# Order and queues of the first transfers, and where GpSimd's masks and bias addition stand

### What is the reference?

```python
# x: (32, 256, 256); ctx_1024: (32, 77, 256); all float32
x = x + xattn0(layernorm(x), ctx)     # 16 heads of 16, keys and values from the 77 context rows
x = x + ffn0(layernorm(x))            # ternary weights, int8-like activations, depthwise conv, SiLU
x = x + xattn1(layernorm(x), ctx, ctx)
x = x + moe(layernorm(x))             # 16 experts, 4 taken of 2 groups, and one shared expert

def xattn(q_in, kv, Wq, bq, Wk, bk, Wv, bv, Wo, bo):
    q, k, v = heads(q_in @ Wq.T + bq), heads(kv @ Wk.T + bk), heads(kv @ Wv.T + bv)
    return merge(softmax(q @ k.T / 4) @ v) @ Wo.T + bo

def weight_quant(w):                  # of both ffn weights, 1024 x 256 each
    scale = 1.0 / clip(mean(abs(w)), 1e-5)
    return clip(round(w * scale), -1, 1) / scale
```

### Which lines change?

All edits act on the first transfers and on four places of the programs:

- Two queues. ScalarE issues the first stream's context, key weights, identity, bias columns, value weights and value bias; SyncE issues the first stream's input in two halves, the query weights, the head mask, the second stream's context and input, the row mask, `bo` and the output weights.
- The bias table `att_brow` is loaded in parts with a semaphore each: 77 of 128 rows of the value bias, and `bo`, per layer. The second layer's parts are loaded later.
- The feed-forward weights are issued by ScalarE behind the first stream's `xn`, with a semaphore for each of the four pieces.
- VectorE takes its statistics by halves of the input. The bfloat16 identity is made behind the second stream's value addition. ScalarE runs one small activation ahead of its programs.
- GpSimd adds `bo` behind `vals` (step `pt` 0, 0) instead of behind `rstd`.
- `TURNS` is another string for all five engines, over the whole kernel.

```diff
@@ TURNS @@
-    "sp": "00011010001100111000000110010111001111101110010110000110011",
+    "sp": "01010100011100000000111010101001011100110111001110111001100",
...
@@ -423,24 +428,21 @@
...
-            sp.dma_start(streams[0].xin[:], streams[0].x_dram).then_inc(streams[0].x_in, 16)
-            sp.dma_start(streams[0].ctxT[:], streams[0].ctx_dram).then_inc(streams[0].ctx_in, 16)
-            sp.dma_start(att_w[:, 0, 1], dram["att_w"][:, 0, 1]).then_inc(att_in[0, 1], 16)
-            sp.dma_start(ident[:], dram["ident"]).then_inc(ident_in, 16)
-            sp.dma_start(att_w[:, 0, 2], dram["att_w"][:, 0, 2]).then_inc(att_in[0, 2], 16)
-            for name, tile in (("att_bcol", att_bcol), ("att_brow", att_brow)):
-                sp.dma_start(tile[:], dram[name]).then_inc(bias_in, 16)
+            def load_x(st, half):
+                rows = slice(half * T // 2, (half + 1) * T // 2)
+                sp.dma_start(st.xin[:, rows, :], st.x_dram[:, rows, :]).then_inc(st.x_in[half], 16)
+
+            load_x(streams[0], 0)
+            load_x(streams[0], 1)
             sp.dma_start(att_w[:, 0, 0], dram["att_w"][:, 0, 0]).then_inc(att_in[0, 0], 16)
-            for name, tile in (("headmask", headmask), ("rowmask", rowmask)):
-                sp.dma_start(tile[:], dram[name]).then_inc(mask_in, 16)
+            sp.dma_start(headmask[:], dram["headmask"]).then_inc(headmask_in, 16)
             for st in streams[1:]:
-                sp.dma_start(st.xin[:], st.x_dram).then_inc(st.x_in, 16)
                 sp.dma_start(st.ctxT[:], st.ctx_dram).then_inc(st.ctx_in, 16)
+                load_x(st, 0)
+                load_x(st, 1)
+            sp.dma_start(rowmask[:], dram["rowmask"]).then_inc(rowmask_in, 16)
+            sp.dma_start(att_brow[:, 0, 1], dram["att_brow"][:, 0, 1]).then_inc(bo_in[0], 16)
             sp.dma_start(att_w[:, 0, 3], dram["att_w"][:, 0, 3]).then_inc(att_in[0, 3], 16)
-            for i in range(FF_PIECES):
-                sp.dma_start(raw_ff[i], dram["ff_w1" if i < FF_PIECES // 2 else "ff_w2"][:, ff_columns(i)]).then_inc(ff_in, 16)
-            for name, tile in (("conv_w", conv_w), ("conv_b", conv_b)):
...
@@ -463,6 +465,8 @@
...
                         for i in range(4):
                             sp.dma_start(att_w[:, 1, i], dram["att_w"][:, 1, i]).then_inc(att_in[1, i], 16)
+                        sp.dma_start(att_brow[0:CTX, 1, 0], dram["att_brow"][0:CTX, 1, 0]).then_inc(bv_in[1], 16)
+                        sp.dma_start(att_brow[:, 1, 1], dram["att_brow"][:, 1, 1]).then_inc(bo_in[1], 16)
                         for name, tile in (("gate_w", gate_w), ("gate_b", gate_b), ("tri_g", tri_g)):
                             sp.dma_start(tile[:], dram[name]).then_inc(gate_in, 16)
                     elif s == ("ln", 1):
@@ -752,9 +757,24 @@
...
+            act.dma_start(streams[0].ctxT[:], streams[0].ctx_dram).then_inc(streams[0].ctx_in, 16)
+            act.dma_start(att_w[:, 0, 1], dram["att_w"][:, 0, 1]).then_inc(att_in[0, 1], 16)
+            act.dma_start(ident[:], dram["ident"]).then_inc(ident_in, 16)
+            act.dma_start(att_bcol[:], dram["att_bcol"]).then_inc(bcol_in, 16)
+            act.dma_start(att_w[:, 0, 2], dram["att_w"][:, 0, 2]).then_inc(att_in[0, 2], 16)
+            act.dma_start(att_brow[0:CTX, 0, 0], dram["att_brow"][0:CTX, 0, 0]).then_inc(bv_in[0], 16)
+            act.wait_ge(dve_setup, 1)
+            nc.scalar.activation(warm[:], neg_half[:], ACT.Identity, scale=1.0).then_inc(act_warm, 1)
+
...
+            def load_ffn():
+                for i in range(FF_PIECES):
+                    act.dma_start(raw_ff[i], dram["ff_w1" if i < FF_PIECES // 2 else "ff_w2"][:, ff_columns(i)]).then_inc(ff_in[i], 16)
+                for name, tile in (("conv_w", conv_w), ("conv_b", conv_b)):
+                    act.dma_start(tile[:], dram[name]).then_inc(conv_in, 16)
...
@@ -796,7 +816,7 @@
                             act.wait_ge(st.kblk_ready, l * NB * KD)
                         else:
-                            act.wait_ge(bias_in, N_BIAS)
+                            act.wait_ge(bcol_in, 16)
                         act.wait_ge(st.bank_full["C"], st.filled("C", s))
                         for o in range(KD):
                             a = nc.scalar.activation(st.kT[:, o, :], bank["C"][:, o * 256:o * 256 + CK], ACT.Identity,
...
@@ -808,11 +828,14 @@
                         ln = LN_INDEX[s]
                         src = st.xin if s == ("ln", 0) else st.xr
                         if s == ("ln", 0):
-                            act.wait_ge(st.x_in, 16)
+                            for half in range(2):
+                                act.wait_ge(st.x_in[half], 16)
                         act.wait_ge(st.rstd_ready, 2 * (ln + 1))
                         for t in range(T):
                             nc.scalar.activation(st.xn[:, t, :], src[:, t, :], ACT.Identity, bias=st.shift[:, t:t + 1],
                                                  scale=st.rstd[:, t:t + 1]).then_inc(st.xn_ready, 1)
+                        if s == ("ln", 0) and st is streams[0]:
+                            load_ffn()
                     elif what == "oT":
                         yield
                         half = slice(2 * s[2] * P, (2 * s[2] + 2) * P)
...
@@ -970,7 +993,7 @@
                 i = s[1]
                 if i < FF_PIECES:
-                    dve.wait_ge(ff_in, 16 * FF_PIECES)
+                    dve.wait_ge(ff_in[i], 16)
                     nc.vector.tensor_reduce(wsum[:, i:i + 1], raw_ff[i], AX, ALU.add, apply_absolute_value=True).then_inc(wsum_ready, 1)
                 elif i == FF_PIECES:
                     for j, b in enumerate("AB"):
...
@@ -1043,13 +1066,11 @@
...
-            nc.vector.memset(ones[:], 1.0)
+            nc.vector.memset(ones[:], 1.0).then_inc(dve_setup, 1)
             for st in streams:
                 nc.vector.memset(st.v_rows[:], 0.0)
                 nc.vector.memset(st.cand[:, :, E:], BIG)
                 nc.vector.memset(st.top4[:, :, TOPK:], BIG)
-            dve.wait_ge(ident_in, 16)
-            nc.vector.tensor_copy(ident_b[:], ident[:]).then_inc(dve_setup, 1)
...
@@ -1057,28 +1078,32 @@
                     if what in ("ln", "lnf", "mln"):
                         yield
                         if s == ("ln", 0):
-                            dve.wait_ge(st.x_in, 16)
-                            tile_stats(st, st.xin, range(T))
+                            for half in range(2):
+                                dve.wait_ge(st.x_in[half], 16)
+                                tile_stats(st, st.xin, range(half * T // 2, (half + 1) * T // 2))
                             yield
                         yield from layernorm_stats(st)
                     elif what == "vals":
                         yield
                         l = s[1]
                         if l == 0:
-                            dve.wait_ge(mask_in, N_MASK)
-                            dve.wait_ge(bias_in, N_BIAS)
+                            dve.wait_ge(rowmask_in, N_ROWMASK)
                             for b in range(NB):
                                 st.links.mark(nc.vector.tensor_copy(st.vals[:, b, :, :, HD], rowmask[:]))
                         else:
                             dve.wait_ge(st.v_out, 16 * l)
+                        dve.wait_ge(bv_in[l], 16)
                         dve.wait_ge(bank_full["D"], st.filled("D", s))
                         for b in range(NB):
                             ins = nc.vector.tensor_tensor(st.v_keys[:, b, :, :],
                                                           bank["D"][0:CTX, b * D:(b + 1) * D].rearrange("p (h d) -> p h d", h=HEADS),
                                                           att_brow[0:CTX, l, 0, :].rearrange("p (h d) -> p h d", h=HEADS), ALU.add)
                         ins.then_inc(bank_free["D"], 1)
+                        if l == 0 and st is streams[-1]:
+                            dve.wait_ge(ident_in, 16)
+                            nc.vector.tensor_copy(ident_b[:], ident[:]).then_inc(ident_b_ready, 1)
                     elif what == "sc":
                         yield
                         _, l, t, c = s
...
@@ -1276,16 +1301,6 @@
                         nc.gpsimd.tensor_tensor(st.rstd[:], st.var_eps[:], neg_half[:], ALU.pow).then_inc(st.rstd_ready, 1)
                         pool.wait_ge(st.rstd_ready, 2 * ln + 1)
                         nc.gpsimd.tensor_tensor(st.shift[:], st.neg_mean[:], st.rstd[:], ALU.mult).then_inc(st.rstd_ready, 1)
-                        if what == "ln":
-                            yield
-
-                            l = s[1]
-                            src = st.xr if l == 1 else st.xin
-                            if l == 0:
-                                pool.wait_ge(bias_in, N_BIAS)
-                            pool.wait_ge(st.xn_ready, (ln + 1) * T)
```

(69 more changed lines are left out.)

### What did one profiled run look like?

One profiled execution on the slowest core, in us unless ns is written; L12 is line 12 of the kernel. 1 busy time (PEld: TensorE's weight loads), 2 busy tenths in 40 slices (PEclk: granted clock), 3 DMA queues, 4 the chain that ended last, 5 costly groups with the idle time before them and its releaser, 6 DMA issues.

```text
span 411.0 us, 5219 instructions; the slowest of 8 cores (405.5 to 411.0 us)
## 1 busy us (share of the span) xinstructions
PE 336.5 (82%) x1880; PEld 265.3 (65%) x1880; DVE 280.4 (68%) x532; ACT 182.4 (44%) x310; POOL 190.4 (46%) x146
## 2 busy tenths in 40 slices
PE   0799999981344367659999999898999999999996
PEld 0546898750212143428778788776878888888885
DVE  0549877879999978797776756456646655466533
ACT  0454463676557043123753724262544445354430
POOL 0377592035225658151720101442865655568672
PEclk9999999996566586688999969999999999999999
DMA  6956106100000011000420112222645446294002
GB/s 135 273 122 124 15 2 184 48 0 2 0 2 0 0 14 17 2 1 0 69 55 26 38 40 87 97 89 69 204 128 121 152 152 198 71 232 115 0 2 102
DMA packets 33093, 30.69 MB, mean 75 GB/s; under 512 B 22284, under 2 KB 24972, under 8 KB 33068
## 3 DMA queue, kind: packets, MB, share of 16 engines
q1 hardware_dynamic: 33068, 30.37, 28.3%
HBM read 28.61 MB, written 1.74 MB: 74 GB/s over the span
## 4 chain that ended last, share of the span: by engine, by line
PE 58%; DVE 23%; ACT 7%; POOL 5%; issue 4%; DMA 2%; SPq 0%; DVEq 0%; ACTq 0%; POOLq 0%
PE bank_B L732 9%; PE bank_A L732 9%; PE bank_D L621 7%; PE bank_C L746 5%; PE bank_D L746 5%; PE bank_C L607 4%; PE bank_B L594 4%; PE bank_A L594 4%; DVE arena L958 3%; DVE arena L952 3%; PE bank_B L647 3%; DVE arena L966 3%; ACT xn L814 3%; DVE arena L1201 2%; DMA ident<-in_ident 2%
## 5 line engine op out<-in xcount | busy, mean ns | idle before, releaser
L1349 POOL TENSOR_TENSOR u_lo<-arena,u_hi 128x512 fp32r<-128x512 f32 x34 | 45.4, 1339 | 53.8 <-ACT u_hi L899 53.4
L1343 POOL TENSOR_TENSOR arena<-arena 128x512 f32<-128x512 f32 x32 | 43.7, 1373 | 29.8 <-DVE arena L1241 22.4
L1225 DVE TENSOR_TENSOR w_lo<-raw_w,w_hi 128x768 fp32r<-128x768 f32 x34 | 40.5, 1193 | 23.8 <-ACT w_hi L873 23.6
L757 ACT ACTIVATE arena<-bank_C 128x512 f32<-128x512 f32 (+1 forms) x48 | 25.0, 522 | 50.9 <-PE bank_C L607 50.9
L899 ACT ACTIVATE u_hi<-arena 128x512 fp32r<-128x512 f32 x34 | 21.4, 630 | 52.8 <-DVE arena L1253 52.5
L1253 DVE SCALAR_TENSOR_TENSOR arena<-arena,bank_B 128x512 f32<-128x512 f32 x34 | 23.2, 687 | 30.9 <-POOL arena L1343 22.2
L1329 POOL TENSOR_TENSOR arena<-arena 128x512 f32<-128x512 f32 x16 | 21.2, 1325 | 45.4 <-ACT arena L781 45.4
L621 PEld LDWEIGHTS bank_D<-vals,arena 128*128 128x128 f32 (+1 forms) x320 | 40.4, 194 | 1.2 <-issue 0.5
L621 PE MATMUL bank_D<-vals,arena 128*128 128x51 f32 (+3 forms) x320 | 40.2, 268 | 0.0
L1276 POOL TENSOR_TENSOR rstd<-var_eps,neg_half 128x4 f32<-128x4 f32 x8 | 9.3, 1158 | 57.0 <-DVE var_eps L936 57.0
L873 ACT ACTIVATE w_hi<-raw_w 128x768 fp32r<-128x768 f32 x34 | 28.3, 837 | 7.8 <-PE bank_D L746 7.5
(11 more groups left out here) (164 smaller groups left out, 898.8 us busy)
## 6 DMA issues: line engine op xcount, KB each, us to landing
raw_w<-in_moe_w SPq DMA_DIRECT2D x34, 384.0 KB, 3.6
arena<-comb_rows SPq DMA_DIRECT2D x16, 512.0 KB, 5.3
att_w<-in_att_w SPq DMA_DIRECT2D x8, 256.0 KB, 7.3
raw_w<-in_ff_w SPq DMA_DIRECT2D x4, 512.0 KB, 10.8
xin<-in_x SPq DMA_DIRECT2D x2, 512.0 KB, 6.8
out<-xr SPq DMA_DIRECT2D x4, 256.0 KB, 2.2
v_rows_scratch<-v_keys SPq DMA_DIRECT2D x4, 154.0 KB
v_rows<-v_rows_scratch SPq DMA_DIRECT2D x8, 72.0 KB, 3.0
```

Source lines behind the costliest of these rows:

```text
L757: return nc.scalar.activation(out, src, func, **kw).then_inc(st.bank_free[b], 1)
L1225: nc.vector.tensor_tensor(st.w_lo[:, n % SPLIT_SLOTS, :], st.raw[:, n % RAW_SLOTS, :], st.w_hi[:, n % SPLIT_SLOTS, :].bitcast(F32), ALU.su ...
L1343: nc.gpsimd.tensor_tensor(st.m_tanh[:, n % 2, :], st.m_tanh[:, n % 2, :], st.comb_b[:, c % 2, j, :], ALU.mult).then_inc(st.u_ready, 1)
L1349: nc.gpsimd.tensor_tensor(st.u_lo[:, n % 2, :], st.m_t[:, n % 2, :], st.u_hi[:, n % 2, :].bitcast(F32), ALU.subtract).then_inc(st.ulo_read ...
```

### How long did it take before?

| | before |
|---|---|
| median of 3 runs (lowest to highest) | 411.89 us (411.26 to 413.59) |
| span of the profiled execution, slowest core (core 3) | 411.0 us |
| spans of all 8 cores | 405.5 to 411.0 us |
| TensorE busy | 336.5 us, 82% |
| VectorE busy | 280.4 us, 68% |
| ScalarE busy | 182.4 us, 44% |
| GpSimd busy | 190.4 us, 46% |
| chain that ended last | PE 58%, DVE 23%, ACT 7%, POOL 5%, issue 4%, DMA 2% |

### What did the forecast say?

The prediction took waits, not an engine's work, to bind the first 25 us: 6.2 us removed, first scores some 5 us earlier, 1.5 us lost to issuing, net about 4 us less, 407.9 us; range 402.0 to 413.0 us.

### Did it help?

The kernel now needs 2.7% less time.

The kernel after takes 400.86 us (399.67 to 401.55, 4 runs) against 411.57 us for the kernel before in the same comparison: ratio 0.9733, 95% interval 0.9704 to 0.9762. The prediction was 407.9 us, with a range from 402.0 to 413.0 us.

The account below looks back on a forecast made before the run.

Parts of the forecast that it names:

- the first 25 us alone: Up to the first scores at 24.90 us: waits bind there, not an engine's work, and the change acts there.
- some us to either side, with no sign in the rows: Rest of the kernel: the new turns were worth some us faster or slower, with nothing in the rows to tell which.
- the 4 us credited to the start: First 25 us: the net gain forecast for the whole kernel, about 4 us less, giving 407.9 us.
- The first scores were to come 5 us earlier: First stream's first scores: at about 19.5 us instead of 24.90 us, some 5 us earlier.
- The wait of the statistics for the identity: VectorE's statistics at the start, held until 11.07 us: removal, with the later input half's time, worth an estimated 2.5 us.
- the table load: ScalarE's table load at the start: 1.28 us to come off the path to the first scores.
- issuing of the feed-forward weights: ScalarE, mid-chain at the start: some 3 us of issuing ahead of its next read-out, 1.5 us counted on the path.
- An earlier start was to be passed on to the end as a shift: After the first scores TensorE, then VectorE, is nearly full, so earlier scores shorten the kernel if turns are equally good.
- the 6.2 us of waits removed at the start: Path to the first scores: identity wait 2.5 us, table load 1.28 us and bias addition 2.37 us, together 6.2 us.
- what was set against them: Start: ScalarE's issuing of feed-forward weights, 1.5 us on the path; the bias addition returns later where GpSimd has room.
- the one case told was a loss: Feed-forward and expert stages: new turns hold up VectorE or TensorE beyond the start's gain, 414.5 us; slower by over 0.5%: 0.13.

### Why was the prediction right in its direction and wrong in its size and cause?

**Main cause.** The kernel became 2.7% faster because of the new order of turns in its second half, where one stream's second attention runs beside the other stream's feed-forward part and then beside the experts. That is the last item of the change, `TURNS`, and neither the transfers nor the four places of the programs that the title and the list put first. With the transfers as before and only the order new (and the bias addition moved as that order wants it) the kernel took 402.74 us, ratio 0.9763; with all edits of the transfers, the bias addition moved and the old order 410.48 us, ratio 0.9995 (0.9961 to 1.0028); with the old order up to about 165 us and the new one from there 402.28 us. The whole change takes 400.86 us, the kernel before 411.57 us, ratio 0.9733. On the slowest core TensorE's work is the same, 336.5 and 336.4 us, and its idle time 11.1 us less, of which 7.6 us lie between 150 and 200 us and 3.3 us between 250 and 290 us; by the medians of the 8 cores its idle time is 7.0 us and its busy time 5.7 us less. The direction of the forecast came out right by luck: it was to come from the start, and that gave nothing.

**The change was taken to act on the first 25 us alone.** The prediction put the new turns over the rest at "some us to either side, with no sign in the rows", that is, at nothing in its sum. This is the step that failed: this term was the whole gain (ratio 0.9763 with the order alone), and the 4 us credited to the start measured nothing (ratio 0.9995). A sign was there, in a stage that was not looked into: from 150 to 200 us TensorE was busy for only 34.37 of 50 us, and waits of it for VectorE (5.7 us for the maximum over the hidden blocks, 4.3 us in four parts for the blocks of the last feed-forward product) held up the other stream's steps behind them. ScalarE had emptied the bank of that stream's transposes at 177.85 us and got the next ones only at 185.98 us. The Trainium skill says of TensorE's matmuls, in "PSUM — Partial Sum Buffer", section "Engine vs sequencer instructions", that they start and complete in program order. The trace agrees: the transposes ran at 184.88 us, right behind the last block waited for. With the order new only from about 165 to 195 us, the wait of 4.3 us for the blocks was gone and the kernel took 408.48 us; with the order new only behind 195 us, that wait stood at 4.6 us, the three waits after 250 us (1.6, 0.9 and 0.6 us before) had shrunk to 0.6 us, and it took 406.61 us. The two gains add up. The wait of 5.7 us for the maximum is not tied to the order in the same way: it stood at 4.0 us in the kernel with the old order and the new transfers, and at 2.6 us in the one with the order new behind 195 us only.

**The first scores were to come 5 us earlier.** They did not, with either order. The wait of the statistics for the identity and the table load were put at 2.5 and 1.3 us, 3.8 us together. By the medians of the 8 cores the first `xn` came 1.9 us earlier in the kernel after (12.21 against 14.11 us) and 2.8 us earlier with the old order (11.36 us); on core 3, from whose rows the forecast was made, it was 5.8 us (10.20 against 15.98 us). But the first scores came at 26.04 us in the kernel after and at 22.95 us with the old order, against 23.04 us before. In the kernel after TensorE had the second stream's work ahead of them. With the old order TensorE waited up to 2.0 us for the value weights, and ScalarE, whose issuing of the feed-forward weights was put at 1.5 us, sat idle for 1.2 to 2.7 us, by the core, ahead of the keys' read-out; how much of the loss is due to each was not tried.

**An earlier start was to be passed on to the end as a shift.** This stays open, as there was no earlier start of the scores to pass on. In the kernel before, the three cores whose first scores came at 21.27 to 21.76 us ended at 405.5 to 407.3 us, and the five with 23.02 to 24.90 us at 408.3 to 411.0 us, which speaks for it. In the kernel after, the 2.9 us that TensorE was ahead on core 3 at 34 us (23.66 against 20.73 us of work) were gone by 150 us (99.7 against 99.8); why is not shown.

**More queues.** The Trainium skill, "DMA: Bandwidth & Descriptors", section "Issuing engines are not separate DMA queues", says that transfers issued by different engines end up on the same 16 DMA engines, so that only time on the issuing sequencer is saved. The runs agree as far as the end goes: all edits of the transfers together, at the old order, have the ratio 0.9995. Nor did the key weights come earlier by the medians of the 8 cores: the keys' first matmul ran at 9.12 us instead of 8.94, though on core 3 it was 7.10 instead of 10.85.

**The range.** It ended at 402.0 us and the kernel took 400.86 us. Its sum held the 6.2 us of waits removed at the start, less what was set against them, and nothing for the order, for which the one case told was a loss (414.5 us, with no working from rows); the stage from 150 to 200 us alone had 15.6 us of idle TensorE.

### What carries over to other kernels?

When a change rewrites the order of an engine's whole program, ask of every stage, and not only of the place where the rest of the change acts, which engine idles there and what ready work stands behind its waits. In a kernel of two interleaved streams, try to put a step that takes its operands piece by piece from a slower engine behind the other stream's ready steps; here that was worth 2 us at one place. Before an earlier start is credited, compare the work done by the limiting engine at a few fixed times, and do it for all cores: the first scores of one execution lay 3.6 us apart, more than the transfers moved them.

### What was not expected of the hardware?

The same matmuls took twice as long right after a stretch with waits. In the kernel after, on core 3, four matmuls of 512 columns took 3.75 us, and the next four 1.96 us:

```profile
160.51 3.75 PE L579 MATMUL bank_D<-arena,att_w 128*128 128x512 f32 x4 [1.01 <-ACT arena L771]
164.05 1.96 PE L579 MATMUL bank_C<-arena,att_w 128*128 128x512 f32 x4
```

The stages around them (columns: stretch, its length, PE, PEld, DVE, ACT and POOL busy, TensorE's granted clock, DMA share, GB/s) show the granted clock at 0.51, close to the 1.2 GHz level, and then at the full 2.4 GHz:

```profile
152.00:157.00 5.00, 2.06 (x11) 1.21 (x9) 4.97 (x15) 1.37 (x3) 1.58 (x3) 1.00 0.01 1
157.00:160.50 3.50, 2.08 (x8) 1.19 (x9) 3.50 (x1) 3.39 (x8) 1.99 (x2) 0.55 0.48 44
160.50:164.30 3.80, 3.79 (x5) 1.73 (x6) 3.07 (x4) 0.63 (x2) 3.80 (x4) 0.51 0.43 42
164.30:166.00 1.70, 1.70 (x5) 0.45 (x4) 1.59 (x1) 0.68 (x1) 1.70 (x2) 1.00 0.00 0
```

From 152 to 157 us, ahead of the fall, TensorE was busy for 2.06 of 5 us. So part of the busy time in the middle stages is the same work at half the clock, and filling a wait there may give back more than the wait itself. The 8 cores point that way: by their medians the same work took 5.7 us less busy time, besides 7.0 us less idle time, with a granted clock from 150 to 200 us of 0.86 to 0.93 after against 0.76 to 0.83 before. No run here changes the clock alone.
